# Pipelined last layer: who multiplies the inner activations by the norm weights

**Profiler page.** One profiled execution on the slowest core, in us unless ns is written; L12 is line 12 of the kernel. 1 busy time (PEld: TensorE's weight loads), 2 busy tenths in 40 slices (PEclk: granted clock), 3 DMA queues, 4 the chain that ended last, 5 costly groups with the idle time before them and its releaser, 6 DMA issues.

```text
span 2178.3 us, 32383 instructions
## 1 busy us (share of the span) xinstructions
PE 1721.9 (79%) x11002; PEld 1285.1 (59%) x11002; DVE 1453.5 (67%) x2617; ACT 862.5 (40%) x1906; POOL 609.5 (28%) x591
## 2 busy tenths in 40 slices
PE   3673677889996799999999997895114999977874
PEld 1352365557673388887888884474112788745542
DVE  7996568499996565655565656798875422237886
ACT  2330017378883233332233330485221344334443
POOL 0132113233322354544445441231114300012111
PEclk8775789999997699999999998998556899988986
DMA  6000000000000234343333410000002000010000
GB/s 264 0 1 0 5 0 1 20 29 0 0 1 32 53 109 111 106 113 101 84 114 105 111 50 0 3 2 25 0 0 78 1 0 0 2 76 1 10 10 20
DMA packets 25962, 89.20 MB, mean 41 GB/s; under 512 B 5348, under 2 KB 5862, under 8 KB 23974
## 3 DMA queue, kind: packets, MB, share of 16 engines
q1 hardware_dynamic: 25894, 88.31, 13.5%
HBM read 85.16 MB, written 2.62 MB: 40 GB/s over the span
## 4 chain that ended last, share of the span: by engine, by line
PE 63%; DVE 19%; issue 9%; ACT 6%; POOL 3%; DVEq 0%; DMA 0%; POOLq 0%; ACTq 0%; SPq 0%
PE ps L1831 17%; PE ps L1844 8%; PE ps L324 5%; PE ps L1015 5%; PE ps L2150 4%; PE ps L2131 4%; PE ps L1046 3%; PE ps L1024 3%; ACT WORK L1188 2%; PE ps L1065 2%; DVE h L254 1%; PE ps L1422 1%; PE ps L675 1%; DVE stats L243 1%; PE ps L308 1%
## 5 line engine op out<-in xcount | busy, mean ns | idle before, releaser
L1831 PE MATMUL ps<-hT_all,moe_cut 128*128 x1536 | 381.9, 398 | 0.0
L1831 PEld LDWEIGHTS ps<-hT_all,moe_cut 128*128 128x128 f32 x1536 | 281.8, 189 | 62.2 <-issue 3.0
L1188 ACT ACTIVATE WORK<-WORK 128x64 f32<-128x64 f32 (+1 forms) x896 | 250.7, 363 | 18.1 <-DVE WORK L1103 18.0
L1868 POOL TENSOR_TENSOR moe_cut<-bits,ones 128x512 fp32r<-128x512 f32 (+1 forms) x128 | 138.6, 1082 | 286.7 <-PE ps L1844 197.3
L1844 PEld LDWEIGHTS ps<-moe_cut,moe_in_cut 128*128 128x128 f32 x1536 | 199.6, 188 | 14.0 <-DVE moe_in_cut L1725 2.9
L1844 PE MATMUL ps<-moe_cut,moe_in_cut 128*128 128x256 f32 x1536 | 202.6, 281 | 2.5 <-DVE moe_in_cut L1725 2.5
L1725 DVE TENSOR_TENSOR moe_in_cut<-WORK,moe_in_cut 128x512 fp32r<-128x512 f32 x128 | 143.7, 1122 | 87.9 <-ACT moe_in_cut L1763 87.9
L1015 PE MATMUL ps<-WORK 128*128 128x512 f32 x320 | 169.2, 615 | 11.5 <-POOL WORK L1234 8.9
L1718 DVE TENSOR_TENSOR WORK<-WORK 128x512 f32<-128x512 f32 x128 | 88.7, 693 | 129.4 <-ACT WORK L1761 129.4
L1763 ACT CAST moe_in_cut<-WORK 128x512 fp32r<-128x512 f32 x128 | 79.4, 621 | 204.8 <-DVE WORK L1722 204.8
L282 POOL TENSOR_TENSOR veps<-mv,epsilons 128x4 f32<-128x4 f32 x44 | 21.4, 487 | 493.3 <-DVE mv L247 493.0
(11 more groups left out here) (362 smaller groups left out, 3679.7 us busy)
## 6 DMA issues: line engine op xcount, KB each, us to landing
WORK<-moe_wT SPq DMA_DIRECT2D x128, 256.0 KB, 4.0
bits<-moe_weights SPq DMA_DIRECT2D x64, 384.0 KB, 4.3
WORK<-w_in SPq DMA_DIRECT2D x4, 1024.0 KB, 6.9
LATE<-w3f SPq DMA_DIRECT2D x1, 3072.0 KB, 13.0
ctx<-ctx_in SPq DMA_DIRECT2D x1, 2048.0 KB, 17.2
LATE<-f SPq DMA_DIRECT2D x1, 2048.0 KB, 22.4
ctxT<-ctxT_in SPq DMA_DIRECT2D x1, 2048.0 KB, 30.2
out<-x SPq DMA_DIRECT2D x4, 512.0 KB, 2.6
```

The lines of the kernel that those rows point to most:

```text
L1188: ins = act.activation(row_of, row_of, ACT.Exp, bias=att_max[:, k % 4, a:a + 1])
L1831: ins = pe.matmul(ps[:, bank, :], cut[:, a, first:first + P], hT_parts[b][:, c, bass.ds(at, N)], start=(c == 0 and (a, b) == (0, 1)), stop ...
L1868: pool.tensor_tensor(high, moe_slot[n][:, part], ones[:, 0:1].to_broadcast([P, width]), ALU.mult)\
```

**Starting point.**

| | before |
|---|---|
| median of 3 runs | 2176.74 us |
| lowest and highest | 2173.16 and 2176.82 us |
| the profiled execution's own time | 2180.07 us |
| its span in the profile | 2178.3 us |
| busy: TensorE, VectorE, ScalarE, GpSimd | 79%, 67%, 40%, 28% |
| last layer, 1904 to 2178 us: the same engines | 193.4, 189.2, 109.1, 49.4 us |

**Reference program.**

```python
def rms_norm(x, weight, eps=RMS_EPS):
    var = jnp.mean(xf * xf, axis=-1, keepdims=True)
    return weight * (xf * jax.lax.rsqrt(var + eps)).astype(x.dtype)
...
h = jax.nn.silu(bit_linear(x, w_gate)) * bit_linear(x, w_up)   # 1024 features
h = rms_norm(h, ln_weight)
return bit_linear(h, w_down)      # rounds h by its largest absolute value per token
```

**Change tried.** The product of an inner tile with the norm weights leaves VectorE's `weighted` step and becomes the first operation of GpSimd's `bit_root` step for the same tile. It has its own semaphore, on which VectorE waits ahead of the reduction to the largest absolute value. The two small operations of the root follow the product on GpSimd. No order of steps is changed.

```diff
+             "bit_down", "bit_weighted")
...
             def weighted(g, j):
                 inner = bit_in[:, j % 2, :]
-                dve.wait_ge(S["bit_ssq_ready"], g * GB + (j + 1))
-                dve.tensor_tensor(inner, inner, wide_of("ln3"), ALU.mult).then_inc(o.sem, o.one())
-                dve.wait_ge(o.sem, o.now())
+                dve.wait_ge(S["bit_weighted"], g * GB + (j + 1))
                 dve.tensor_reduce(bit_max[:, j:j + 1], inner, AX.X, ALU.max, apply_absolute_value=True).then_inc(o.sem, o.one())
...
             def bit_root(g, j):
                 col = slice(j, j + 1)
+                inner = bit_in[:, j % 2, :]
                 pool.wait_ge(S["bit_ssq_ready"], g * GB + (j + 1))
+                pool.tensor_tensor(inner, inner, wide_of("ln3"), ALU.mult).then_inc(S["bit_weighted"], 1)
                 pool.tensor_tensor(bit_veps[:, col], bit_ssq[:, col], eps_of(RMS_EPS, 1), ALU.add).then_inc(o.sem, o.one())
```

More of the change, by code:

```diff
@@ L2224, in decoder @@
              "bit_in_ready", "bit_ssq_ready", "bit_rms_ready", "bit_inq_ready", "bit_inT_psum", "bit_inT_ready",
-             "bit_down")
+             "bit_down", "bit_weighted")
         SLOTS3 = G + 3
```

**Estimate beforehand.** TensorE and VectorE alternating in the last layer's closing chain were taken as the bound, GpSimd's list position deciding. Delay that stays 10, plus end 4, minus relief 4, gave about +10 us: 2187 us, between 2177 and 2195 us.

**Outcome.** Change in run time: +0.92%.

| | before | after |
|---|---|---|
| median | 2175.34 us of 6 runs | 2197.0 us of 6 runs |
| lowest and highest | 2173.16, 2183.07 us | 2194.03, 2199.24 us |
| profiled execution's own time, its span | 2180.07, 2178.3 us | 2194.39, 2192.6 us |

The kernel became slower: the ratio is 1.0092, 95% interval 1.0076 to 1.0108, which is 20 us (16.5 to 23.5).

A forecast was written before the change was run, and what follows sets the result against it.

The forecast's parts named there:

- The direction and the place: Last layer, first and third tiles with a memory attention in flight: product waits behind memory norm's root; slower, 2187 us forecast.
- The delay at each of the six tiles: First and third tiles in three slots: product done about 2048.1 instead of 2044.89, reduction 3.2 us later, 19 us in all.
- How much of it stays: After later idle time, about 1 us left after a first tile, 2.3 us after a third: 10 us in three slots.
- the cushion that it saw after one first tile: After a first tile VectorE waits 1.84 us and TensorE has other work, so about 1 us of delay is left.
- A slower product: Last slot, nothing overlaps: product slower by 0.7 to 1.1 us lengthens the chain for some four tiles, by 4 us.
- Relief of VectorE elsewhere: VectorE, with products moved off it, gives back some 4 us elsewhere.
- the second and fourth tiles: GpSimd is idle when they come; product starts earlier than VectorE would have begun, and this about cancels.
- The prediction's rival: Memory norm's delay wholly covered by TensorE; ten remaining tiles gain about 0.6 us each: 2171 us; faster by over 0.2%: 0.10.

**Why the prediction was wrong.**

The main cause of the measured loss is a queue, GpSimd's in-order list, not the product's speed as such. With only the six products on GpSimd that stand in its list behind the memory norm's root, the inverse root that it takes for the memory attention's norm (first and third tile of groups 0 to 2), the kernel lost 12.0 of the 20 us; with only these six put back on VectorE 5.4 us were left. In the trace after the change the squares of such a tile were ready 2.8 us (group 1's first tile) and 3.6 us (its third) ahead of the statistics that the root needs, but GpSimd takes its list in order: root, then a product of 2.35 us. VectorE, whose next step needs the product, stood still for 3.7 us in place of 1.2 us of work of its own. Some 5 to 6 us more come from the last five tiles, where no attention is worked on beside them and the product lies bare in the chain.

Below, "lag" is how far a step lies behind the same step of the kernel before, each counted from the first operation of its last layer; a delay "stays" as far as the lag is still there when the next such tile begins.

Point by point:

- The direction and the place were right: slower, by VectorE waiting out root and product at these six tiles. The size was not: 10 us were forecast, 2187 us, with 2195 us as the upper bound, and 20 us, 2197.0 us, were measured.
- The delay at each of the six tiles was forecast as 3.2 us, 19 us in all; it was 2.56 us in the trace, 15.4 us in all. The product was longer than the 2.1 us assumed (2.35), but the root ahead of it became shorter: its first operation took 1.09 us before, beside VectorE's product, and 0.20 us now.
- How much of it stays was forecast as about 1 us after a first tile and 2.3 us after a third, 10 us in three slots. By the prediction's own numbers, 3.2 less 1.84 and less 0.71 us of idle time, it would have been 1.4 and 2.5 us, 11.6 us. Measured were 13.4 us. After the third tiles 2.06, 1.30 and 2.55 us stayed, 5.9 us for 6.9 forecast. After the first tiles 2.55, 0.52 and 4.46 us stayed, 7.5 us for 3 forecast. The forecast took the cushion that it saw after one first tile, that of group 1, for all three. In the timelines of TensorE (start, us, operation, wait ahead of it) the memory norm's transpose, L2636 before and L2634 after, shows the difference; L2671 and L2669 are products of the feed-forward part. Before, in the slots of groups 0, 1 and 2:

```profile
1992.74 3.70 PE L324 MATMUL ps<-hT,W_A 128*128 128x512 f32 x8
1996.44 1.09 PE L2636 MATMUL ps<-const,LATE 128*128 128x128 f32 x8
...
2043.42 1.91 PE L2671 MATMUL ps<-bits,WORK 128*128 128x512 bf16 x4
...
2046.33 3.60 PE L324 MATMUL ps<-hT,W_A 128*128 128x512 f32 x8
2049.76 1.04 PE L2636 MATMUL ps<-const,LATE 128*128 128x128 f32 x8
...
2098.50 1.09 PE L2636 MATMUL ps<-const,LATE 128*128 128x128 f32 x8 [1.09 <-DVE LATE L2314]
2099.58 1.04 PE L2671 MATMUL ps<-bits,WORK 128*128 128x512 bf16 x4
```

  VectorE's norm that the first two of these transposes need, before:

```profile
1995.00 1.38 DVE L2314 TENSOR_SCALAR LATE<-x,WORK 128x256 f32<-128x256 f32 x4
...
2046.08 1.38 DVE L2314 TENSOR_SCALAR LATE<-x,WORK 128x256 f32<-128x256 f32 x4
```

  After:

```profile
1988.50 3.70 PE L324 MATMUL ps<-hT,W_A 128*128 128x512 f32 x8
1994.76 1.09 PE L2634 MATMUL ps<-const,LATE 128*128 128x128 f32 x8 [2.56 <-DVE LATE L2314]
...
2043.51 1.02 PE L2669 MATMUL ps<-bits,WORK 128*128 128x512 bf16 x4
...
2045.24 3.60 PE L324 MATMUL ps<-hT,W_A 128*128 128x512 f32 x8
2050.45 1.09 PE L2634 MATMUL ps<-const,LATE 128*128 128x128 f32 x8 [1.60 <-DVE LATE L2314]
...
2103.25 1.97 PE L2634 MATMUL ps<-const,LATE 128*128 128x128 f32 x8 [5.02 <-DVE LATE L2314]
2105.01 1.91 PE L2669 MATMUL ps<-bits,WORK 128*128 128x512 bf16 x4
```

  In the slots of groups 0 and 1 the same projections of the linear attention (L324) stand just ahead of the transpose. Before the change the norm of group 0 was ready at 1996.38 us and its transpose began at 1996.44: no cushion, and TensorE now waits 2.56 us. The norm of group 1 was ready at 2047.46, and the transpose began only at 2049.76: 2.30 us of cushion, and TensorE now waits 1.60 us. Some 1.5 us of that cushion come from TensorE's clock in that execution: TensorE had stood idle for 2.40 us, and from 2042.2 to 2046.4 us its granted clock was 0.55 to 0.63, most of the time the lower of its two levels (1.2 GHz). At the same steps after the change, behind 0.71 us of idle time, it was 1.00 (2.4 GHz), and the steps ahead of the projections took 2.9 us in place of 4.3. In the slot of group 2 the linear attention has no group left, TensorE already waited 1.09 us for that norm, and the wait became 5.02 us. Behind that wait TensorE ran at a granted clock of 0.50 (2103.2 to 2107.0 us), the lower level, where it was 1.00 at the same steps before: the transpose took 1.97 us for 1.09 and the product with the up weights behind it 1.91 us for 1.04, which adds 1.5 us to the lag. So the clock moved what stayed, up and down; the six jumps of 2.56 us themselves lie between steps of GpSimd and VectorE alone.
- A slower product was forecast to lengthen the end by 4 us: it was 5.1 us between the traces, with 0.8 to 1.2 us at each of the five products. Between them the lag rises once by 0.8 us and falls twice, by 0.5 and 0.4 us. The rise is TensorE's clock, granted at 0.61 over this part for 0.70 before: a product with the up weights took 1.89 us for 1.04.
- Relief of VectorE elsewhere was forecast to give back some 4 us: nothing was given back, and this is the step that failed outright. Outside the six tiles and the end only the second and fourth tiles are left, and the prediction had already said that these about cancel. In the traces the second and fourth tiles of groups 0 and 1 fall back by a further 0.1 to 0.5 us against the step ahead of them: VectorE waits 1.27 and 1.67 us there in group 1, where its own product took 1.21 us. Group 2's second tile wins 0.45 us, which is lost again by the next. An operation that the next step of an engine has to wait for leaves no free time on that engine by going elsewhere.

The sum measured is 13.4 + 5.1 - 0, less 0.5 us by which the trace of after was ahead when the inner tiles began, 18.0 us, for 10 + 4 - 4 forecast. The prediction's rival was 2171 us, if TensorE's other work covered the delay of the memory norm and the shorter list of VectorE gained at the other ten tiles. Neither came: TensorE waited 2.56, 1.60 and 5.02 us for that norm, and VectorE's list became shorter in work by 19.4 us and longer in waits at this step by 40.2 us.

Of the product's speed the Trainium skill (GPSIMD Engine Reference, section 3.1, Elementwise) has 4497 ns on GpSimd for a 2048-wide two-input addition against 2293 ns on VectorE, 1.96 times as long. The product of this change agrees: 2348 ns for 1024 wide, against 1210 ns on VectorE before, 1.94 times. Another product of that shape on GpSimd, elsewhere in this kernel, took 1898 ns.

**What to carry to other kernels.**

Before an operation goes to an engine with idle time, look at what stands ahead of it in that engine's list and when that is released: here the list's order alone, with every product still on GpSimd, was worth 8.7 of 20 us. Count relief only where the engine relieved has something else to do in the meantime; if its next step needs the result, compare the time from the inputs being ready to the result on either engine. And read a cushion slot by slot, not from one place: the transpose behind the same projections had 0.06 us to spare in one slot and 2.30 us in the next, some 1.5 us of them from a lower clock of TensorE in that execution. In the slot where the pipeline drains, the work that could cover a delay is missing. No variant tried here was faster than the kernel before: they took 5.4 to 14.2 us more, the whole change 20 us.

**What the runs showed of the hardware.**

GpSimd and VectorE hold each other up on some operations. With GpSimd's list turned round, a VectorE operation with one scalar per partition (128x1024, f32 in and out) that started 0.23 us into GpSimd's product took 2.67 us, and 0.74 to 0.75 us otherwise; it ended 0.56 us after the product did. That came three times, at three tiles. The other way round, in the kernel before, a GpSimd operation on 128x4 elements that began beside VectorE's product of two operands took 1.09 us, and 0.20 us once that product was gone. So part of what moving the product cost or gave depends on what runs beside it.

The Trainium skill (SBUF — State Buffer, section Who interferes with whom) describes this as one shared pair of ports, locked by one engine at a time: a two-input operation of VectorE contends with GpSimd operations that read, and a `tensor_scalar` in a two-port mode and a GpSimd operation keep each other out for a whole instruction. Both observations agree with it, 2.67 against 0.745 us and 1.09 against 0.20 us. That the rounding runs in such a mode is inferred from its 0.745 us, against 1.22 us for VectorE's reduction of a tile of the same size. That this holding back is what the kernel with the turned list lost is read from its trace; a kernel without it wasn't tried.
